# Scan stage: additions to y one scan later, third and fourth token block turned one step later

### What is the reference?

```python
dA = jnp.exp(dt[..., None] * A[None, None])
dBx = dt[..., None] * Bs[:, :, None, :] * xc[..., None]

def step(h, inp):
    dA_t, dBx_t, C_t = inp
    h = jnp.clip(dA_t * h + dBx_t, -10000.0, 10000.0)
    y = jnp.einsum('bds,bs->bd', h, C_t)
    return (h, y)
```

### What does the change do?

Two conditions change. On DVE, `add_y` for token blocks 0 and 2 of the state before stands behind the scans of channel blocks 1 and 3, where it stood behind those of 0 and 2. On PE, token block 1 of the state before is turned at step 0 as it was; block 2 is turned at step 2 (it was step 1), block 3 at step 3 (it was step 2), ahead of block 0 of the current state, which stays at step 3. No instruction is added or taken away.

```diff
             for b in range(B):
                 for q in range(S * MI):
                     g, k = b * S + q // MI, q % MI
-                    if k < MI - 1 and g:
-                        turn_state(g - 1, k + 1)
+                    if k != 1 and g:
+                        turn_state(g - 1, max(k, 1))
                     beside(b, q)
                     if k == MI - 1:
                         turn_state(g, 0)
...
                         scan(g, k)
                     elif k == 0:
                         clipped_scans(g)
-                    if g and k % 2 == 0:
-                        add_y(g - 1, k)
+                    if g and k % 2:
+                        add_y(g - 1, k - 1)
                     beside(b, q)
```

### What did one profiled run look like?

The page is one execution under the profiler, slowest core; times in us unless marked ns, Lnnn a source line. Parts: engine busy times, 40 slices in busy tenths (PEclk is TensorE's granted clock), DMA queues, the critical chain, the costliest instruction groups (busy, mean ns, idle before and its releaser), DMA issues. The chain is left out here.

```text
span 2058.8 us, 23823 instructions
## 1 busy us (share of the span) xinstructions
PE 1626.3 (79%) x7594; PEld 1135.9 (55%) x7594; DVE 1134.3 (55%) x2041; ACT 794.2 (39%) x1352; POOL 635.0 (31%) x574
## 2 busy tenths in 40 slices
PE   6999999985676867877656566586888837999997
PEld 4767676762555656666534322365656524666664
DVE  5787878864889888889923311464334431111111
ACT  4333334313797886887701110132222101222221
POOL 4222222220556656567710100120002132322322
PEclk9999999997798998989957876798999968999999
DMA  3000010000000000000043079108500065111111
GB/s 116 1 14 29 3 38 3 15 0 33 1 1 1 1 1 1 1 1 1 1 166 131 0 272 394 76 0 242 171 1 21 21 240 207 31 31 32 31 31 21
DMA packets 54793, 122.75 MB, mean 60 GB/s; under 512 B 8896, under 2 KB 41536, under 8 KB 46688
## 3 DMA queue, kind: packets, MB, share of 16 engines
q1 hardware_dynamic: 44896, 104.86, 14.4%
q0 software_dynamic: 9792, 16.60, 3.9%
HBM read 91.91 MB, written 29.53 MB: 59 GB/s over the span
## 5 line engine op out<-in xcount | busy, mean ns | idle before, releaser
L883 DVE TENSOR_TENSOR_SCAN s_hs<-s_dA,bank 128x512 f32<-128x512 f32 x256 | 300.1, 1203 | 3.6 <-PE bank L600 1.5
L611 PE MATMUL bank<-ident,s_hs 128*128 128x128 f32 x1024 | 169.4, 292 | 59.6 <-DVE s_hs L883 50.8
L600 PE MATMUL bank<-ident,s_w 128*128 128x128 f32 x1024 | 169.9, 292 | 47.6 <-DVE s_hs L883 32.9
L2071 PE MATMUL bank<-s_w,s_xT 128*128 x468 | 202.1, 568 | 1.7 <-DVE s_hh L2184 1.3
L1000 POOL TENSOR_TENSOR s_w<-s_dtxT,s_bc 128x512 f32<-128x512 f32 x128 | 132.9, 1040 | 160.0 <-PE bank L600 155.4
L742 ACT ACTIVATE s_dA<-s_dt,s_neg_a 128x512 f32<-128x512 f32 x256 | 174.2, 713 | 14.5 <-DVE s_hs L883 14.3
L611 PEld LDWEIGHTS bank<-ident,s_hs 128*128 128x128 f32 x1024 | 125.3, 149 | 83.7 <-DVE s_hs L883 65.5
L600 PEld LDWEIGHTS bank<-ident,s_w 128*128 128x128 f32 x1024 | 127.3, 150 | 79.2 <-DVE s_hs L883 42.2
L39 PE MATMUL bank<-xT,w_in_high 128*128 128x512 f32 x512 | 164.8, 398 | 2.0 <-DVE xT L294 2.0
L1009 POOL TENSOR_TENSOR s_y<-s_y,s_part 128x512 f32<-128x512 f32 x120 | 154.1, 1284 | 12.6 <-ACT s_part L754 12.6
L359 DVE SCALAR_TENSOR_TENSOR acc<-bank,taps,acc 128x511 f32<-128x511 f32 (+2 forms) x192 | 143.1, 746 | 24.5 <-ACT acc L248 20.0
(11 more groups left out here) (347 smaller groups left out, 2926.7 us busy)
## 6 DMA issues: line engine op xcount, KB each, us to landing
s_W<-in_s_W SPq DMA_DIRECT2D x32, 1024.0 KB, 15.2
expert_rows<-s_pad SPq DMA_DIRECT2D x8, 2193.0 KB, 20.5
s_Wg<-in_s_Wg SPq DMA_DIRECT2D x16, 1024.0 KB, 18.5
s_w<-in_s_w SPq DMA_DIRECT2D x8, 1408.0 KB, 13.9
s_w<-in_s_w SPq DMA_DIRECT2D x8, 640.0 KB, 15.1
w_in<-in_W_inT SPq DMA_DIRECT2D x4, 1024.0 KB, 6.9
w_out<-in_W_outT SPq DMA_DIRECT2D x4, 512.0 KB, 3.4
s_w_in<-in_s_in SPq DMA_DIRECT2D x2, 1024.0 KB, 5.1
```

The source lines that it names most:

```text
L600: mm = pe.transpose(bank[DB[c]][:, t * P:(t + 1) * P], w[:, g % 2, t, c * P:(c + 1) * P], ident[:, :])
L611: mm = pe.transpose(bank[HB[t % 2]][:, c * P:(c + 1) * P], hs[:, g % 2, c, t * P:(t + 1) * P], ident[:, :])
L883: dve.tensor_tensor_scan(hs[:, g % 2, c, :], dA[:, (g * MI + c) % AHEAD, :], bank[DB[c]][:, :], 0.0, ALU.mult, ALU.add).then_inc(hs_ready, 1)
L2071: mm = pe.matmul(bank[bk][:, 0:c1 - c0], xT[:, i % 3, k, :], w13[:, bass.ds(expert[i], 1), k, c0:c1].rearrange("p o c -> p (o c)"), start= ...
```

### What were the times without the change?

| | before |
|---|---|
| device time, median of 3 runs | 2062.16 us (2057.24 to 2065.3) |
| the profiled execution, its own time | 2060.61 us |
| its span | 2058.8 us |
| TensorE granted clock, mean | 0.903 |
| first and last start of a scan | 532.0 and 1024.6 us |
| DVE busy in 700 to 750 us | 43.56 us |

### Did it help?

New time over old: 1.0083, so slower.

The changed kernel takes 2078.72 us (median of 4 runs, 2075.11 to 2081.52), the kernel before 2061.36 us beside it (2057.24 to 2065.3): a ratio of 1.0083, 95% interval 1.0058 to 1.0109. It is slower by about 17 us. The profiled execution took 2078.14 us, its span is 2076.3 us, its mean granted clock 0.904 (0.903 before). From the first scan's start to the last one's it takes 509.0 us (534.0 to 1043.0), before 492.6 us (532.0 to 1024.6), so nearly all of the loss, 16.4 us, lies in the scan stage.

A forecast was written before the change was run, and what follows sets the result against it. The vector engine was taken to pace the scan stage. Three batches at 3 + 1.5 - 1 - 0.7 gave about 8.5 us gain, plus 1.5 us for last batch and tail: 2052 us, range 2037 to 2065.

The forecast's parts named there:

- I charge 1 us per batch: Scan stage: block 3 turned nearer the scan needing its buffer and scaled later by ScalarE, 1 us lost per batch.
- 3 + 1.5 us per batch: Additions to y: 3 of 3.9 us of waits removed by later block 0 additions, 1.5 us given back on block 2.
- the wait of 0.43 us at 736.45 us: Addition's wait on a turned state; the forecast took two near 0.43 us per batch into its 3.9 us.
- the vector engine sets the pace: Scan stage: vector engine busy 43.56 of 50 us, waiting longest for turned states ahead of additions, 33.2 us in 32 waits.
- The charge of 0.7 us at a batch's border: Batch border: PE's turning starts one addition later, 0.7 us lost per batch.
- strongest way to slower: PE holds blocks 0 and 3 longer, scans wait 0.3 us in 60 states, 18 us, near 2080 us; slower 0.13.

### Why was the prediction wrong?

The forecast was 2052 us, faster, range 2037 to 2065; measured were 2078.72 us against 2061.36.

**The main cause.** Token block 3 of each state is turned one step later, behind a turning of input that has to wait for the scan of channel block 2. Moved alone, with everything else as before, this one turning takes the kernel to 2077.4 us, 15.6 us more than the kernel before beside it; put back alone in the changed kernel, it brings 2062.9 us. ScalarE, which scales that block and works through its list in order, waits 87.8 us for turned blocks instead of 40.0 and comes late to the table loads, Silu and convolution input of the next batch. At one such place it waited 2.59 us for the block (0.96 before), PE then stood 3.15 us for its weighed input (0.64), and the vector engine's convolution waited 3.93 us (0.54). When ScalarE's work for the next batch is put ahead of the scaling, the changed kernel takes 2069.23 us, so some 9 of the 17 us go through ScalarE's list. The kernel before takes 2066.77 us with the same move, so between these two the change costs only 2.5 us; but a kernel that the move itself made slower may hide a part of the loss, and which way the other 8 us go is not shown.

In the changed kernel's trace the table load of 716.07 us needs nothing of block 3, and the convolution ahead of its Silu had ended at 713.02 us. Still it starts only when the scaling of block 3 that began at 715.37 and took 0.69 us has ended, though ScalarE had stood idle for 2.59 us. The Trainium skill, "TensorE: Matmul & The Clock Gate", section "Architectural detail: the array is 16× 32×32, not 1× 128×128", says that ScalarE's queue is strict first in, first out. The trace agrees.

**The step that failed worst: "I charge 1 us per batch" for block 3.** Block 3 moved alone cost 15.6 us, some 5 us for each of the three batches with work for a next one. The step named both effects, the scans that need the buffer free and ScalarE's later scaling, but sized them by the projections standing between. It left out the turning of input that waits for a scan, and what stands behind the scaling in ScalarE's list. The whole change made the stretches of the three batches 6.2, 4.1 and 6.5 us longer. The matmuls between were the smaller part: with block 3 turned behind the step's matmuls, but ahead of the input turning, the kernel took 2067.05 us.

**The gain that was expected, 3 + 1.5 us per batch from the additions' waits.** More of those waits went than was forecast, and none of it became time. Of the 33.2 us before, 14.2 were waits on block 0 and 19.0 waits on block 2; the forecast had the waits on block 2 keep most of their size, but 2.4 us were left of both. It also counted the wait of 0.43 us at 736.45 us to block 0, where it is one on block 2. With the additions and block 2 moved and block 3 put back, the kernel took 2062.9 us, ratio 0.9999; with the additions moved alone, 2066.78 us. What they no longer waited, the convolution (1.6 us before, 11.1 with block 3 put back), the copy of the state factors (0, then 7.5) and the step sizes (0, then 7.4) waited instead, for the same ScalarE and PE chains. In these states the vector engine was not the limit, it only reached its wait at another instruction. So the premise that "the vector engine sets the pace" was too broad: it holds in the quiet states, those without work for a next batch, where there was nothing to gain.

**The charge of 0.7 us at a batch's border,** for a turning that starts one addition later there, does not show: the first gating of y in a batch waited 2.41, 2.41 and 1.37 us for PE, before 2.15, 2.60 and 1.47.

**The forecast's strongest way to slower, to 2080 us,** had nearly the time, and half of the mechanism. PE was held by the later additions as it said, 35.6 us (0.3 before), but this cost nothing: with block 3 put back it was 48.5 us, in a kernel as fast as before. Scans do wait for turned states, 17.9 us, but in 13 waits and not in each of 60 states; all but one of the 13 fall in the batches with work for a next one. What that wait costs by itself is not shown: with ScalarE's work put first it was still 14.0 us, in a kernel only 2.5 us slower than the kernel before with the same move. That the time came close to 2080 us was in part luck.

What stays open is the split between ScalarE's queue and the scans' buffer, since putting ScalarE's work first costs the kernel before some 7 us of itself. A third state buffer, which would take the scans' wait away alone, was not tried.

### What carries over to other kernels?

Before an operation is moved later, look at each engine that waits for it and at all that stands behind that wait in the engine's list (here 7.2 us of ScalarE's work, from the first table load to the next convolution input). A wait at an instruction of the pacing engine is worth removing only if no other chain ends just behind it; ask which instruction would wait next, and for whom. A kernel with one half of the diff undone tells both in one run.

### What was not expected of the hardware?

The clock added to PE's delay. PE had no instruction from 718.54 to 721.69 us in the changed kernel; the projection behind that took 3.16 us, the one before it 1.88. The busy time by stretch, PE clock as a share of full speed in the seventh number, shows the granted clock at 0.56 after PE had stood idle, so mostly at the lower level of 1.2 GHz, and back at 2.4 GHz after it:

```profile
718.60:721.60 3.00, 0.00 (x0) 0.00 (x0) 1.56 (x2) 2.97 (x5) 1.05 (x2) 1.00 0.00 0
721.60:725.50 3.90, 3.81 (x8) 2.05 (x9) 1.41 (x2) 3.68 (x6) 1.27 (x1) 0.56 0.02 4
725.50:728.00 2.50, 2.44 (x22) 2.17 (x21) 1.83 (x4) 1.71 (x3) 0.00 (x0) 1.00 0.00 0
```

At the same work in the kernel before PE stood only 0.64 us, and the projection took 1.88 us. So behind its wait for another engine PE lost, at this place, 1.28 us more (3.16 - 1.88). Over the scan stage the granted clock was 0.93, before 0.94; what the clock took of the 17 us no run took apart.
